# First gate block in halves and a rewritten VectorE order in a quantised feed-forward

### Which function is being tuned?

```python
def act_qdq(x):                      # 16 bits
    scale = jnp.maximum(jnp.max(jnp.abs(x)) / 32767.0, 1e-12)
    return jnp.clip(jnp.round(x / scale), -32768.0, 32767.0) * scale
x = act_qdq(x)
up = act_qdq(x @ lpbq_dequant(w_up).T)
gate = act_qdq(x @ lpbq_dequant(w_gate).T)
sig = fixed_qdq_u16(jax.nn.sigmoid(gate))     # 1/65536 steps
gate = act_qdq(gate * sig)                    # called m here
o = act_qdq(gate * up)
return o @ lpbq_dequant(w_down).T
```

### Which lines change?

The first gate block goes through GI, SIG and SQ in two halves, with the semaphore counts of `sig_ready` and `sq_ready` shifted to match. VectorE's loop of up maxima, SQ passes and m maxima becomes an explicit sequence, and the last block's m maximum is taken in halves. The last two W1 rounds move behind the three kept pairs' rounding; round 5 moves ahead of the wait for m's scale. GpSimd's share of o waits for its own copy of m alone. TensorE runs 10, 7 and 4 identity matmuls at three places around the exchanges of the up and m maxima.

```diff
--- before.py
+++ after.py
@@ -47,7 +47,7 @@
 ROWS_AFTER = (6, 5)
 UP_PAIRS = 2 * IC
 KEPT = 3
-ROUND_AT = (0, 3, 3, 3, 3, 2)
+ROUND_AT = (0, 3, 3, 3, 3, 0)
 X_TURNS = ((0, 2), (1, 1), (2, 1))
 X8_BANKS = (6, 4, 6, 6)
 X8_TURNS = {(0, 0): 2, (0, 2): 3}
@@ -464,15 +464,15 @@
             pc.step(pool.memset(W1D[1][:, I1:IC * P], 0.0))
             pool.sem_inc(s_("pad"), 1)
             for k in range(IC):
-                pool.wait_ge(s_("sq_ready"), k + 1)
                 for z in range(2):
+                    pool.wait_ge(s_("sq_ready"), k + 2 if k else z + 1)
                     part = slice(GATE_HALF * z, GATE_HALF * z + GATE_HALF)
                     pool.tensor_tensor(GUI[:, k, part], GI[k % 2][:, part], SQ[k % 2][:, part], ALU.mult).then_inc(s_("m_pool"), 1)
             for n in range(3):
                 pool.wait_ge(s_("w1_round"), (IC, 2 * IC, 2 * IC + DC)[n])
                 pool.tensor_copy(W1Q[n], W1Q[n].bitcast(I16)).then_inc(s_("w1_ints"), 1)
             for k in range(IC):
-                pool.wait_ge(s_("mq_ready"), k + 1)
+                pool.wait_ge(s_("mqp_ready"), k + 1)
                 pool.wait_ge(s_("ui_ready"), 2 * k + 2)
                 pool.tensor_tensor(GUI[:, k, 0:O_SHARE], MQP[k % 2], UI[k][:, 0:O_SHARE], ALU.mult).then_inc(s_("o_pool"), 1)
 
@@ -763,8 +763,14 @@
 
             def sigmoid_steps(k):
 
-                dve.wait_ge(s_("sig_ready"), k + 1)
+                dve.wait_ge(s_("sig_ready"), k + 2)
                 dve.tensor_scalar(SQ[k % 2], SIG[k % 2], 65536.0, 65535.0, ALU.mult, ALU.min).then_inc(s_("sq_ready"), 1)
+
+            def first_steps(z):
+
+                part = slice(GATE_HALF * z, GATE_HALF * z + GATE_HALF)
+                dve.wait_ge(s_("sig_ready"), z + 1)
+                dve.tensor_scalar(SQ[0][:, part], SIG[0][:, part], 65536.0, 65535.0, ALU.mult, ALU.min).then_inc(s_("sq_ready"), 1)
 
             def up_scale():
                 dve.wait_ge(s_("u_max"), UP_PAIRS)
@@ -777,22 +783,39 @@
                 dve.wait_ge(s_("m_pool"), 2 * k + 2)
                 return dve.tensor_reduce(gmx[:, k, 0:1], GUI[:, k], AX.X, ALU.max, apply_absolute_value=True)
 
-            for j in range(3):
-                up_max(j)
-            for k in range(IC - 1):
-                sigmoid_steps(k)
-                for j in (2 * k + 3, 2 * k + 4):
-                    if j < UP_PAIRS:
-                        up_max(j)
-                if k == IC - 2:
-                    up_scale()
-                elif k > 0:
-                    m_max(k - 1)
-            sigmoid_steps(IC - 1)
-            for k in range(IC - 3, IC):
-                last = m_max(k)
-            vc.step(last)
-            dve.tensor_reduce(col(0), gmx[:, 0:IC, 0], AX.X, ALU.max).then_inc(s_("part_max"), 1)
+            def last_m_max(z):
+
+                dve.wait_ge(s_("m_pool"), 2 * IC - 1 + z)
+                return dve.tensor_reduce(gmx[:, IC - 1 + z, 0:1], GUI[:, IC - 1, GATE_HALF * z:GATE_HALF * z + GATE_HALF], AX.X, ALU.max, apply_absolute_value=True)
+
+            up_max(0)
+            up_max(1)
+            first_steps(0)
+            up_max(2)
+            first_steps(1)
+            up_max(3)
+            sigmoid_steps(1)
+            up_max(4)
+            m_max(0)
+            up_max(5)
+            sigmoid_steps(2)
+            up_max(6)
+            m_max(1)
+            up_max(7)
+            sigmoid_steps(3)
+            up_max(8)
+            up_max(9)
+            m_max(2)
+            sigmoid_steps(4)
+            up_max(10)
+            up_max(11)
+            up_scale()
+            sigmoid_steps(5)
+            m_max(3)
+            m_max(4)
+            last_m_max(0)
+            vc.step(last_m_max(1))
+            dve.tensor_reduce(col(0), gmx[:, 0:IC + 1, 0], AX.X, ALU.max).then_inc(s_("part_max"), 1)
             all_max()
             scale16(50, 2, unit=48)
             vc.step(dve.tensor_scalar(col(52), col(51), col(48), None, ALU.mult))
@@ -1221,8 +1244,9 @@
             for k in range(IC):
                 if k >= 2:
                     act.wait_ge(s_("m_pool"), 2 * (k - 1))
-                ac.step(act.activation(GI[k % 2], GU[:, k], ACT.Copy, scale=sc[:, 46:47]))
-                act.activation(SIG[k % 2], GI[k % 2], ACT.Sigmoid, scale=sc[:, 42:43]).then_inc(s_("sig_ready"), 1)
+                for part in (slice(0, T),) if k else (slice(0, GATE_HALF), slice(GATE_HALF, T)):
+                    ac.step(act.activation(GI[k % 2][:, part], GU[:, k, part], ACT.Copy, scale=sc[:, 46:47]))
+                    act.activation(SIG[k % 2][:, part], GI[k % 2][:, part], ACT.Sigmoid, scale=sc[:, 42:43]).then_inc(s_("sig_ready"), 1)
                 for i in range(sum(ROUND_AT[:k]), sum(ROUND_AT[:k + 1])):
                     w1_round(i)
 
@@ -1239,16 +1263,21 @@
                 if k >= 2:
                     act.wait_ge(s_("o_dve"), k - 1)
                     act.wait_ge(s_("o_pool"), k - 1)
-                act.activation(MQP[k % 2], GUI[:, k, 0:O_SHARE], ACT.Copy, scale=sc[:, 52:53])
+                act.activation(MQP[k % 2], GUI[:, k, 0:O_SHARE], ACT.Copy, scale=sc[:, 52:53]).then_inc(s_("mqp_ready"), 1)
                 act.activation(MQV[k % 2], GUI[:, k, O_SHARE:T], ACT.Copy, scale=sc[:, 52:53]).then_inc(s_("mq_ready"), 1)
 
             act.wait_ge(s_("up_scales"), 1)
-            for u in range(5):
+            for u in range(KEPT):
+                round_up(u)
+            for i in range(sum(ROUND_AT), 2 * IC + DC):
+                w1_round(i)
+            act.wait_ge(s_("w1_round"), 2 * IC + DC)
+            for u in range(KEPT, 6):
                 round_up(u)
             act.wait_ge(s_("m_scales"), 1)
             for k in range(IC):
                 gated(k)
-                for u in ((5,), (6, 7), (8, 9), (10,), (11,), ())[k]:
+                for u in ((6,), (7,), (8, 9), (10,), (11,), ())[k]:
                     round_up(u)
             for n in range(3):
                 for q in range(2):
@@ -1589,9 +1618,12 @@
             across(2)
             for j in range(1, UP_PAIRS):
                 up_first(j)
+            keep_awake(6, 10)
             across(3)
+            keep_awake(6, 7)
             for a in range(2):
                 up_again(a)
+            keep_awake(6, 4)
             across(4)
             for a in range(2, UP_PAIRS - KEPT):
                 up_again(a)
```

### What does the profiler show before the change?

How to read it: one execution, slowest core, us unless ns; L and a number is a source line. 1 busy time by engine, 2 the same in 40 slices (tenths; PEclk the granted TensorE clock), 3 DMA queues, 4 the chain that set the end, 5 groups by cost and what they waited for, 6 DMA issues and landing times.

```text
span 458.2 us, 7972 instructions
## 1 busy us (share of the span) xinstructions
PE 404.3 (88%) x2958; PEld 244.2 (53%) x2958; DVE 361.3 (79%) x742; ACT 310.1 (68%) x480; POOL 157.7 (34%) x147
## 2 busy tenths in 40 slices
PE   2999899879999939988897989999999989869974
PEld 2889688645544413444795754354454544433343
DVE  2779967765887997997885886889999963477987
ACT  4756578696748895895584255578778788439970
POOL 2111099730004787561343340611101100005726
PEclk9999999999999987989998999999999999999998
DMA  7930100625100000000028511423444000000005
GB/s 250 348 117 20 47 0 2 208 68 157 34 2 1 0 0 1 0 1 0 1 71 138 138 57 49 91 43 48 71 72 71 4 3 2 0 1 0 2 0 184
DMA packets 39110, 26.40 MB, mean 58 GB/s; under 512 B 3232, under 2 KB 38432, under 8 KB 38944
## 3 DMA queue, kind: packets, MB, share of 16 engines
q1 hardware_dynamic: 38496, 25.90, 21.9%
q10 hardware_dynamic: 576, 0.00, 0.1%
HBM read 17.37 MB, written 8.39 MB: 56 GB/s over the span
## 4 chain that ended last, share of the span: by engine, by line
PE 49%; DVE 30%; ACT 9%; issue 6%; DMA 3%; POOL 2%; SPq 1%; DVEq 0%; ACTq 0%; POOLq 0%
PE PS L1544 15%; DVE GU L864 5%; PE PS L1621 3%; PE PS L1742 3%; PE PS L1659 3%; PE PS L1715 3%; PE PS L1480 3%; PE PS L1453 3%; PE PS L1435 3%; PE PS L1702 2%; PE PS L1407 2%; DVE gmx L1016 2%; PE PS L1467 2%; PE PS L1474 2%; DVE GU L1009 1%
## 5 line engine op out<-in xcount | busy, mean ns | idle before, releaser
L864 DVE TENSOR_REDUCE GU<-PS 128x2 f32<-128x512 f32 x128 | 83.2, 685 | 14.3 <-PE PS L1659 13.1
L1544 PE MATMUL PS<-KQ,W 128*128 128x512 f16 x396 | 89.8, 387 | 4.4 <-ACT GU L1235 3.8
L1320 ACT ACTIVATE GU<-PS 128x512 f32<-128x512 f32 x128 | 70.7, 599 | 24.7 <-PE PS L1702 24.6
L1544 PEld LDWEIGHTS PS<-KQ,W 128*128 128x128 f16 x396 | 38.9, 99 | 51.2 <-issue 4.2
L1071 ACT ACTIVATE GU<-PS 128x512 f32<-128x512 f32 (+1 forms) x80 | 44.4, 580 | 22.0 <-PE PS L1544 11.6
L1659 PE MATMUL PS<-GU 48*128 48x256 f16 x256 | 43.2, 274 | 5.2 <-DMA GU<-q_scratch 3.2
L1702 PE MATMUL PS<-GU 50*128 50x256 f16 x256 | 40.5, 273 | 0.9 <-DMA GU<-GU 0.2
L470 POOL TENSOR_TENSOR GU<-GU 128x1024 int32<-128x1024 int32 x12 | 28.0, 2358 | 32.2 <-DVE GU L767 32.2
L1621 PE MATMUL PS<-W,GU 128*128 128x256 f16 x288 | 35.0, 280 | 1.4 <-issue 1.4
L1480 PE MATMUL PS<-ident 128*128 128x512 f16 x136 | 36.2, 386 | 0.0
L1715 PE MATMUL PS<-GU 128*32 128x256 f32 x512 | 35.7, 386 | 0.2 <-ACT GU L1320 0.2
(11 more groups left out here) (214 smaller groups left out, 870.4 us busy)
## 6 DMA issues: line engine op xcount, KB each, us to landing
k_scratch<-KQ SPq DMA_DIRECT2D x6, 512.0 KB, 6.2
GU<-k_scratch SPq DMA_DIRECT2D x16, 192.0 KB, 4.0
q_scratch<-KQ SPq DMA_DIRECT2D x48, 64.0 KB, 1.8
GU<-q_scratch SPq DMA_DIRECT2D x16, 192.0 KB, 4.7
out<-H SPq DMA_DIRECT2D x16, 128.0 KB, 1.8
GU<-in_ctx SPq DMA_DIRECT2D x4, 256.0 KB, 3.6
GU<-in_mask_BxS_ik SPq DMA_DIRECT2D x1, 1024.0 KB, 7.5
ui<-in_ctx SPq DMA_DIRECT2D x4, 256.0 KB, 5.6
```

The lines of the kernel that those rows point to most:

```text
L864: dve.tensor_reduce(NMX[:, :, n], bank(of).rearrange("p (c k) -> p c k", c=QT), AX.X, ALU.max, negate=True).then_inc(s_("sm_free"), 1)
L1320: act.activation(PT[:, u, e].rearrange("p c q -> p (c q)"), bank(2 + e), ACT.Exp).then_inc(s_("pt_ready"), 1)
L1544: last = mm(out_, W0[:, n, wz, d * 768 + j * P:d * 768 + j * P + P], XT[xz][:, d, TW * c:TW * c + TW], start=(e == 0 and d == 0), stop=(e ...
```

### How fast was the old version?

| | us |
|---|---|
| median of three runs | 459.29 |
| profiled execution, its own time | 459.99 |
| its span in the profile | 458.2 |
| TensorE busy | 404.3 (88%) |
| VectorE busy | 361.3 (79%) |
| ScalarE busy | 310.1 (68%) |
| GpSimd busy | 157.7 (34%) |

### What was expected?

The prediction took the ScalarE, VectorE and GpSimd loop from gate scale to o scale as the limit; m's 3 us lead, partly lost at round 5 and regained afterwards, gave about 2.9 us gain: 456.4 us, range 454.6 to 458.7.

### Did it help?

Run time went down by 1.1%.

| | before | after |
|---|---|---|
| median of the runs, us | 459.0 (4 runs) | 454.2 (4 runs, 453.7 to 455.34) |
| ratio, 95% interval | | 0.989 (0.9871 to 0.9908) |
| span of the profiled execution, us | 458.2 | 452.3 |
| TensorE busy in 164 to 182 us | 9.90 | 15.44 |
| granted clock in 164 to 172 and 172 to 182 us | 0.73 and 0.71 | 1.00 and 1.00 |

What follows compares the result with a forecast made beforehand.

Steps and rivals of the forecast that it cites:

- the product starts: Gate loop: GpSimd starts near 139.6 instead of 142.73 us; products 1 to 5 near 146.2, 152.1, 158.0, 164.0 and 169.9.
- the lead at m's exchange: End of the gate loop: with the last maximum split, m's partial maximum comes near 176.8 us instead of 179.8.
- round 5 as a loss: Ahead of m's first copy: round 5 needs a late TensorE pair, so the copy starts near 181.0 us, only 1 us ahead.
- the lead at o: Exchange of o: needing VectorE's maxima and 26 identity runs, it comes near 207 us against 210.12.
- the lead of the last round: Loop after m's first copy: one round fewer and TensorE at full clock, so the last round ends near 197.6 us against 200.89.
- fewer collisions with GpSimd: Products of o: GpSimd starts after the first copy, so VectorE's product, stretched to 3.29 us before, collides less.
- The slower rival: Round 5: TensorE at half clock makes its pair take 5.2 us, ScalarE waits, VectorE stretches; about 460.5 us, slower chance 0.07.

### Why the prediction missed its range, and where its steps held

**Main cause.** Distances here are from the first GI, ScalarE's first rounding pass of the gate; m is the product of gate and sigmoid, and an exchange is the passage of a whole-tensor maximum through TensorE. The kernel became faster because m's exchange comes 4.0 us earlier (40.50 us after the first GI instead of 44.49). That takes two edits. The first gate block in halves lets GpSimd start its products 3.1 us earlier; VectorE's new order keeps every later product at the pitch of 5.85 us (a product of 4.68 us and 1.17 us in which VectorE's scaling pass SQ is finished). With the first block whole again and the new order kept, the exchange of m came at 42.70 us, 2.20 later, and the kernel took 456.70 us, still faster than before (0.9939 to 0.9969). With the halves kept and VectorE's old loop put back, product 2 started 19.09 us after the first GI, just as before the change, m's exchange was only 0.70 us earlier than before, and even that was lost behind it to matmuls at half clock; the kernel took 458.58 us, ratio 0.9988 (0.9968 to 1.0008). The identity matmuls alone, added to the kernel before, gave 459.10 us, ratio 1.0001. Of the 3.99 us, 0.42 come from the time between the last product's start and the partial maximum, with the last maximum in halves (not tried alone), and 0.30 from the shorter exchange; the identity matmuls alone gave that shortening too.

**Held: the product starts.** The prediction walked VectorE's written order through with durations of the trace and had the products of blocks 1 to 5 near 146.2, 152.1, 158.0, 164.0 and 169.9 us. On the same time line they came at 146.13, 151.98, 157.83, 163.68 and 169.52.

**Failed: the size of the lead at m's exchange, 3.0 us in the sum.** The lead measured there was 3.99 us, and this is the term by which the gain of 2.9 us was too small. The missing 1.0 us has three parts. The last product started 0.4 us earlier than forecast. The passes from there to the partial maximum took 6.59 us, where the forecast had 6.9. The exchange took 0.58 us instead of 0.88, which was not in the sum.

**Half right: round 5 as a loss.** Round 5 is ScalarE's sixth rounding of an up pair, which the change puts ahead of the first copy of m. The prediction said that it keeps the copy to a lead of 1 us. The lead was 1.64 us. It also said that the loop behind the copy makes up for this, with a last round 3.3 us earlier than before; it was 3.98 earlier. What it did not see is why the place of round 5 costs ScalarE nothing: TensorE forms seven pairs after the exchange, 84 matmuls in 18.3 us without a gap, and the last round starts 19.1 us after the exchange is read, before the change (63.60 - 44.49) and after it (59.62 - 40.50). With round 5 put back behind the first copy, that copy started 2.3 us earlier and the last round at the same 59.62 us. There is a small cost elsewhere: with round 5 put back, VectorE's partial maximum of o came 0.40 us earlier in both profiles (68.59 and 68.61 us against 68.99 and 69.01). Timed side by side, the two kernels took 455.61 and 456.12 us, a tie.

**Partly luck: the lead at o.** The prediction added the lead of the last round to o's exchange by way of TensorE's 26 identity matmuls, and had 3.1 us there; measured were 4.00. That path did decide: the identity matmuls end 4.0 us earlier than before. VectorE's partial maximum came 4.72 us earlier, which no term of the prediction has as a number. It did name the reason, fewer collisions with GpSimd: VectorE's six products of o took 9.0 us instead of 12.1. But TensorE, at a granted clock of 0.82 over its last 9.4 us before the exchange, was 0.8 us late for that maximum. In a profile of the changed kernel without the three added groups of identity matmuls the clock was 1.00 there, and the same partial maximum (68.97 us) led to an exchange read at 69.55 us instead of 70.35.

**The total.** Forecast were 456.4 us, in a range from 454.6 to 458.7; measured were 454.2. With 4.0 us in place of 2.9 the forecast would have been 455.3 us, inside the range. The stretch explains 4.0 of the 4.8 us between the medians. The rest is put down to variation of parts that the change leaves alone, by subtraction: the same kernel, timed again, took 456.12 us in six runs, 2.8 us less than the kernel before beside it, with the same stretch (70.39 us instead of 70.35). In the profiles of this study the first GI started anywhere from 134.96 to 136.50 us, and the part behind the o exchange took from 246.87 to 249.85 us. One piece of it can be seen in the first pair of profiles: from the issue of a query block's first store to the first matmul on what was then loaded back it took 9.17 us in the changed kernel (230.37 to 239.54) and 9.94 us before (235.50 to 245.44), with the same program. So of the 2.2 us between forecast and measured median 1.1 are a sum that was too small (4.0 instead of 2.9), 0.8 are not explained by the stretch, and 0.3 come from the median of before, which was 459.29 at the forecast and 459.0 beside the result. What the range lacked was a term for this variation: the second timing lies 0.3 us from the forecast, and that closeness is luck as well, since the sum behind the forecast was 1.1 us too small.

**The slower rival.** The prediction's way to a slower time was a pair of matmuls at half clock just when ScalarE needs it for round 5. It did not appear in the changed kernel: the granted clock was 1.00 over 164 to 182 us. It did appear in the kernel with VectorE's old loop, where the granted clock was 0.66 over 178.5 to 183.5 us and ScalarE waited 5.55 us for that pair, so the mechanism is real. TensorE had idled 2.46 us ahead of m's exchange there and 1.38 us in the changed kernel; that this difference decides is not shown.

Not tried by themselves: the last block's maximum of m in halves, the two W1 rounds moved behind the kept pairs, and GpSimd's share of o waiting for its own copy alone.

### What carries over to other kernels?

When two engines pass a block back and forth and cannot run their passes together, the pitch of the loop is their sum; find the gaps that are wider than the pitch, and check that a head start survives the order of the other engine's queue, or it is gone within two blocks. A lead at an exchange passes through a following loop in full when that loop is paced by work that starts at the exchange itself, as TensorE's seven pairs here. Follow each engine that the next exchange needs by itself: here TensorE's path gave 4.0 us and VectorE's 4.7, the smaller one counts, and the place of round 5 moved VectorE's path alone, by 0.4 us. Compare stages of a profile by their distance from a common event: here the m exchange lay at 40.47 to 40.52 us after the first GI in all five profiles that shared the halves and the new order, where two medians of the changed kernel lay 1.9 us apart.

### What did the hardware show beyond the forecast?

The clock was granted differently in executions with the same instructions. After 18.3 us of matmuls at full clock and 2.18 us idle, the weight transposes ahead of the o exchange (the 24 of the second group) took 2.77 us in the changed kernel, with a granted clock of 0.85 over 193.7 to 205.2 us, and 1.50 us in the first run with round 5 put back, with 1.00 over the same stretch. Behind the slower transposes the identity matmuls ended after VectorE's partial maximum, behind the faster ones ahead of it. In the kernel with round 5 put back the o exchange was read at 69.17 us in its first profile and at 70.38 us in its second, where the clock fell too. The two levels are 1.2 and 2.4 GHz.

The nine profiles of this study divide by this. In five the granted clock was 0.82 over the 9.4 us ahead of the exchange: the kernel before, the same with the identity matmuls added, both profiles of the changed kernel, and the second with round 5 put back. In the other four it was 1.00 from the transposes to the exchange, with a TensorE idle time of 2.18 or 2.19 us ahead of the transposes in all nine. What decides is not known. What the fall costs depends on the other engine. In the kernel before it cost under 0.1 us, as VectorE's partial maximum came only at 73.71 us; with that maximum at 68.99 us it cost 0.8, and at 68.61 us 1.2. So making VectorE faster has made this exchange depend on TensorE's clock.

The changed kernel, windows from the m exchange to the last pair and from there to the o exchange (busy times of PE, PEld, DVE, ACT and POOL, granted clock, DMA share, GB/s):

```profile
175.30:193.70 18.40, 18.38 (x85) 8.18 (x85) 13.39 (x13) 15.51 (x16) 11.09 (x6) 1.00 0.00 0
193.70:205.20 11.50, 9.34 (x63) 6.27 (x64) 10.40 (x8) 8.38 (x10) 8.36 (x4) 0.85 0.01 1
```

The kernel with round 5 put back, first run, the same two windows:

```profile
176.60:195.00 18.40, 18.33 (x85) 8.15 (x85) 15.12 (x13) 15.67 (x16) 10.45 (x7) 1.00 0.00 0
195.00:205.30 10.30, 7.95 (x63) 4.63 (x64) 9.95 (x8) 8.33 (x10) 7.54 (x4) 1.00 0.01 2
```

A second observation is that GpSimd's early start on its share of o did not end the collision with VectorE, it shortened it: VectorE's first product of o took 2.14 us where it had taken 3.29, and 1.35 us is what such a product takes when GpSimd does not hold it up. The later products gained too: the fourth took 2.93 us before and 1.35 us in the changed kernel.
